# Scores and row maxima in fp32r, two heads in the two row halves of the array, with the product of probabilities and V between the two maximum units

### What is the reference?

```python
q = (x @ w_q).reshape(bs, seq, 32, 16).transpose(0, 2, 1, 3)
k = (x @ w_k).reshape(bs, seq, 8, 16).transpose(0, 2, 1, 3)     # v likewise; k, v repeated 4 times
scores = jnp.einsum('bhqd,bhkd->bhqk', q, k) / jnp.sqrt(jnp.float32(16))
weights = jax.nn.softmax(scores, axis=-1)
o = jnp.einsum('bhqk,bhkd->bhqd', weights, v)
...
x = x + attention(layernorm(x))
x = x + ffn(layernorm(x))       # down(silu(gate(x)) * up(x)), each w + b @ a
```

### Which lines change?

q and k are kept as two fp32r parts in place of three bfloat16 parts. One head contracts over 48 rows (three combinations of parts) instead of 96, plus two rows of the maximum instead of three. The two heads of a pair stand in partitions 0 to 63 and 64 to 127 of q and of a doubled k. Beside each score product stands the product of a maximum unit of the other head. The product of probabilities and V goes behind the second score of a step instead of its end. The three score banks are used in rotation over all scores. The transposed maximum goes through a score bank, and GpSimd splits it into two parts after the transpose instead of three before it.

```diff
-Q_PARTS = (0, 0, 1, 0, 1, 2)
-K_PARTS = (0, 1, 0, 2, 1, 0)
+Q_PARTS = (0, 1, 0)
+K_PARTS = (0, 0, 1)
 QROWS = HD * len(Q_PARTS)
-KROWS = QROWS + PARTS
-SBANK = (4, 5, 6, 4)
+KROWS = QROWS + SPLIT          # SPLIT = 2
+HALF = P // 2
+SBANKS = 3
+def tile_of(unit):
+    return 1 - unit % 2, unit // 2
+def score_bank(r, s):
+    return 4 + (4 * (r % TURN) + s) % SBANKS
+def score_behind(r, s):
+    first = r % TURN == 0
+    return {0: 1, 1: 1, 2: 4}[s] if first and s < 3 else 2
...
-        qaug = [at(f"qaug{i}", [P, 2, SEQ], BF16) for i in range(2)]
-        kaug = [at("kaug0", [P, SEQ], BF16)]
+        qaug = [at(f"qaug{i}", [P, SEQ], F32R) for i in range(2)]
+        kaug = [at("kaug0", [P, SEQ], F32R)]
...
     # projections, ScalarE and VectorE
-                    a.wait_ge(s_res, n + 1)
-                    a.activation(qp[m % 2][:, 1, :], res[n % 2][:, :], ACT.Copy).then_inc(s_q2, 1)
-                    v.tensor_tensor(res[n % 2][:, :], bank[(4, 5, 6, 7, 4)[m]], qp[m % 2][:, 0, :], ALU.subtract)\
+                    v.tensor_tensor(qp[m % 2][:, 1, :], bank[(4, 5, 6, 7, 4)[m]], qp[m % 2][:, 0, :], ALU.subtract)\
                         .then_inc(s_res, 1)
-                    v.wait_ge(s_q2, n + 1)
-                    v.tensor_tensor(qp[m % 2][:, 2, :], res[n % 2][:, :], qp[m % 2][:, 1, :], ALU.subtract)\
-                        .then_inc(s_q3, 1)
...
     # maximum unit, TensorE
-                head, qt = unit // KT, unit % KT
+                head, qt = tile_of(unit)
+                rows = slice(HALF * head, HALF * head + QROWS)
                 ins = pe.matmul(maxslot[q][:, half * 512:(half + 1) * 512],
-                                qaug[pair % 4][0:QROWS, head, qt * P:(qt + 1) * P],
-                                kaug[pair // 2 % 2][0:QROWS, half * 512:(half + 1) * 512],
+                                qaug[pair % 4][rows, qt * P:(qt + 1) * P],
+                                kaug[pair // 2 % 2][rows, half * 512:(half + 1) * 512],
                                 start=True, stop=True)
...
     # score, TensorE
-                if s == 3:
-                    pe.wait_ge(s_exp, 4 * t + 1)
-                elif not isinstance(i, int) or t > 0:
-                    pe.wait_ge(s_exp, 4 * t - (0, 2, 1)[s])
+                if 4 * r + s >= SBANKS or not isinstance(i, int) or i > 0:
+                    pe.wait_ge(s_exp, 4 * t + s - score_behind(r, s))
+                if s == 1 and kt == (T_STEP + 1) % KT and not (isinstance(i, int) and i == TURNS - 1 and r > TURN - KT):
+                    pe.wait_ge(s_mrows, 4 * i + (r - 1) // KT + 2)
                 head, half = s // 2, s % 2
-                pe.matmul(bank[SBANK[s]], kaug[pair // 2 % 2][0:KROWS, kt * P:(kt + 1) * P],
-                          qaug[pair % 4][0:KROWS, head, half * CHUNK:(half + 1) * CHUNK],
+                rows = slice(HALF * head, HALF * head + KROWS)
+                pe.matmul(bank[score_bank(r, s)], kaug[pair // 2 % 2][rows, kt * P:(kt + 1) * P],
+                          qaug[pair % 4][rows, half * CHUNK:(half + 1) * CHUNK],
                           start=True, stop=True).then_inc(s_score, 1)
...
             def step(i, r, with_pv=True, units=2, turned=True, pieces=()):
-                behind_turn = r % KT == (T_STEP + 1) % KT and r > 0
                 for s in range(4):
                     score(i, r, s)
-                    if units and not (behind_turn and s == 0):
-                        if behind_turn and s == 1:
-                            max_unit(i, r, 0, 0)
+                    if units:
                         max_unit(i, r, s // 2, s % 2)
                     if s < len(pieces):
                         project_first(pieces[s])
-                if with_pv:
-                    pv(i, r - 1)
+                    if with_pv and s == 1:
+                        pv(i, r - 1)
                 if r % KT == T_STEP and turned:
                     turn_max(i, r)
```

More of the change, by code:

```diff
@@ L46 @@
 T_BEHIND = 30
-T_STEP = 5
-PARTS = 3
-Q_PARTS = (0, 0, 1, 0, 1, 2)
-K_PARTS = (0, 1, 0, 2, 1, 0)
+T_STEP = 4
+PARTS = 4
+SPLIT = 2
+Q_PARTS = (0, 1, 0)
+K_PARTS = (0, 0, 1)
 QROWS = HD * len(Q_PARTS)
-KROWS = QROWS + PARTS
-SBANK = (4, 5, 6, 4)
+KROWS = QROWS + SPLIT
+HALF = P // 2
+SBANKS = 3
 PVBANK = 7
@@ L62, in unit_of, with column_of, split_rows @@
     return 2 * (r + LEAD) + q
+def tile_of(unit):
+    return 1 - unit % 2, unit // 2
+def column_of(unit):
+    head, qt = tile_of(unit)
+    return head * KT + qt
+def score_bank(r, s):
[3 more added lines that the diff above has]
+    return {0: 1, 1: 1, 2: 4}[s] if first and s < 3 else 2
+def split_rows(t):
+    parts, rows, n = t.shape
+    return t.rearrange("t r n -> (t r n)").bitcast(F32).rearrange("(t r n) -> t r n", t=SPLIT, r=rows)
 def build(nc, x, w_q, w_k, w_v, w_o, w_ffn, lora_a, lora_b, qs, ks, os_, rs, x2s, out):
@@ L105, in build @@
         zl = [at("zl0", [P, DT, CHUNK], F32R)]
-        qp = [at(f"qp{i}", [P, PARTS, CHUNK], BF16) for i in range(2)]
         wp_hi = at("wp_hi", [P, DT, D + 2 * KVD], F32R)
         wp_lo = at("wp_lo", [P, DT, D + 2 * KVD], F32R)
-        res = [at("res0", [P, CHUNK], F32)]
+        qp = [at(f"qp{i}", [P, SPLIT, CHUNK], F32R) for i in range(2)]
         assert cursor[0] <= R3
+        region(R3 - 4 * PIECE)
+        stage = [at("stage0", [P, PIECE], F32)]
         region(R3)
@@ L114, in build @@
         ident = at("ident", [P, P], F32)
-        ident_b = at("ident_b", [P, P], BF16)
         stats = at("stats", [P, CT, 6], F32)
@@ L125, in build @@
         RQ = cursor[0]
-        qaug = [at(f"qaug{i}", [P, 2, SEQ], BF16) for i in range(2)]
-        kaug = [at("kaug0", [P, SEQ], BF16)]
+        qaug = [at(f"qaug{i}", [P, SEQ], F32R) for i in range(2)]
+        kaug = [at("kaug0", [P, SEQ], F32R)]
         v_cur = [at("v_cur0", [P, KT, 32], F32)]
         ZROWS = cursor[0]
-        stage = [at(f"stage{i}", [P, PIECE], F32) for i in range(2)]
+        mturned = at("mturned", [MAXUNITS, P], F32)
+        ones = at("ones", [MAXUNITS, P], F32)
+        mrows = [[at(f"mrows{i}_{part}", [MAXUNITS, P], F32R) for part in range(SPLIT)] for i in range(2)]
+        assert cursor[0] <= R4 + 4 * (2 * DT * CHUNK + CT * D)
         cursor[0] = R4 + 4 * (2 * DT * CHUNK + CT * D)
-        qaug += [at(f"qaug{i}", [P, 2, SEQ], BF16) for i in range(2, 4)]
-        kaug += [at("kaug1", [P, SEQ], BF16)]
+        qaug += [at(f"qaug{i}", [P, SEQ], F32R) for i in range(2, 4)]
+        kaug += [at("kaug1", [P, SEQ], F32R)]
         v_cur += [at("v_cur1", [P, KT, 32], F32)]
@@ L138, in build @@
         o_raw = [at(f"o_raw{i}", [P, CHUNK], F32) for i in range(2)]
+        stage += [at("stage1", [P, PIECE], F32)]
         cursor[0] = max(cursor[0], RP + 4 * (LORA_A_COLS + LORA_B_COLS))
[L140 to L145, removed]
+        negmax = [at(f"negmax{i}", [P, P], F32) for i in range(2)]
         region(RP)
@@ L194, in build @@
         s_proj = sem("projected")
[L195 to L198, removed]
+        s_q1 = sem("qk_hi")
+        s_res = sem("qk_lo")
         s_vev = sem("v_kept")
@@ L214, in build @@
         s_mrows = sem("max_turned_kept")
-        s_pp = sem("max_split_steps")
-        s_split = sem("max_split")
+        s_mhi = sem("max_rows_hi")
+        s_split = sem("max_rows_split")
         s_mrow = [sem(f"max_rows{i}") for i in range(2)]
@@ L314, in build, with turn_bank @@
         LORA_KEPT = [sum(by_dve(n) == by for n in range(LORA_TILES)) for by in (False, True)]
+        q_split = split_rows(qs)
+        k_split = split_rows(ks)
         def slot(i, part):
             return bank[4 + 2 * i + part]
+        def turn_bank(r):
+            return maxslot[0] if r < 0 else bank[score_bank(r + 1, 1)]
         block = ctx.enter_context(nc.Block())
@@ L358, in load_q @@
                 row = (4 * i + r) * 2 * HD
[L359 to L362, removed]
+                for head in range(2):
+                    for s, part in enumerate(Q_PARTS):
+                        at = HALF * head + HD * s
+                        sp.dma_start(qaug[r % 4][at:at + HD, :].bitcast(F32),
+                                     q_split[part, bass.ds(row + HD * head, HD), :]).then_inc(s_q[r % 4], 16)
             def load_k(i, r):
                 row = (2 * i + r) * HD
-                for s, part in enumerate(K_PARTS):
-                    sp.dma_start(kaug[r % 2][HD * s:HD * (s + 1), :], ks[part, bass.ds(row, HD), :])\
-                      .then_inc(s_k[r % 2], 16)
+                for head in range(2):
+                    for s, part in enumerate(K_PARTS):
+                        at = HALF * head + HD * s
+                        sp.dma_start(kaug[r % 2][at:at + HD, :].bitcast(F32), k_split[part, bass.ds(row, HD), :])\
+                          .then_inc(s_k[r % 2], 16)
             for j in range(CT):
@@ L380, in _ @@
                 for m in range(5):
[L381 to L384, removed]
+                    sp.wait_ge(s_res, 5 * c + m + 1)
```

(113 more changed lines are left out.)

3 lines of the change are left out of this document (removed).

### What does the profiler show before the change?

One profiled execution on the slowest core, in us unless ns is written; L12 is line 12 of the kernel. 1 busy time (PEld: TensorE's weight loads), 2 busy tenths in 40 slices (PEclk: granted clock), 3 DMA queues, 4 the chain that ended last, 5 costly groups with the idle time before them and its releaser, 6 DMA issues.

```text
span 1311.5 us, 20443 instructions
## 1 busy us (share of the span) xinstructions
PE 1257.8 (96%) x6499; PEld 638.4 (49%) x6499; DVE 812.7 (62%) x842; ACT 690.1 (53%) x1316; POOL 216.8 (17%) x317
## 2 busy tenths in 40 slices
PE   6399999999999999999999999988999999999998
PEld 5287432222222232232232232234888887888886
DVE  7767888888788788888888888853123124113312
ACT  2243777777777777777777777755202212212111
POOL 5700111212112121121212112130300300200000
PEclk9699999999999999999999999999999999999999
DMA  9233111121111111111121111123101201400200
GB/s 203 80 129 114 47 44 50 36 65 31 56 44 39 56 35 56 39 49 51 30 64 36 49 44 43 43 90 115 57 32 61 100 0 52 141 0 32 64 0 33
DMA packets 51270, 75.70 MB, mean 58 GB/s; under 512 B 12672, under 2 KB 21376, under 8 KB 50560
## 3 DMA queue, kind: packets, MB, share of 16 engines
q1 hardware_dynamic: 51200, 74.89, 19.0%
HBM read 49.56 MB, written 24.90 MB: 57 GB/s over the span
## 4 chain that ended last, share of the span: by engine, by line
PE 88%; DVE 4%; ACT 3%; DMA 2%; issue 2%; SPq 0%; ACTq 0%; DVEq 0%
PE psum L1191 18%; PE psum L1177 18%; PE psum L1078 16%; PE psum L1047 12%; PE psum L1049 12%; PE psum L1048 12%; ACT probs L741 1%; DVE qp L888 1%; DMA den<-inverted_sums 1%; DMA q_parts<-qp 1%; DMA w_raw<-w_q 1%; PE psum L1117 1%; PE psum L1251 0%; DVE negmax L856 0%; PE psum L1093 0%
## 5 line engine op out<-in xcount | busy, mean ns | idle before, releaser
L856 DVE TENSOR_REDUCE negmax<-psum 128x1 f32<-128x1024 f32 x500 | 589.9, 1220 | 130.5 <-PE psum L1078 130.3
L741 ACT ACTIVATE probs<-psum 128x512 f32<-128x512 f32 x1024 | 530.5, 602 | 158.6 <-PE psum L1177 158.5
L1177 PE MATMUL psum<-qaug,kaug 99*128 99x512 bf16 x1024 | 384.0, 382 | 10.3 <-ACT probs L741 9.0
L1078 PE MATMUL psum<-kaug,qaug 96*128 96x512 bf16 x1024 | 380.2, 380 | 1.7 <-DVE negmax L856 1.7
L1191 PE MATMUL psum<-probs,v_cur 128*32 128x512 f32 x2048 | 272.7, 605 | 0.1
L1177 PEld LDWEIGHTS psum<-qaug,kaug 99*128 99x128 bf16 x1024 | 98.1, 98 | 297.8 <-ACT probs L741 205.8
L986 DVE TENSOR_TENSOR act<-psum,act 128x512 f32<-128x512 f32 (+1 forms) x44 | 30.4, 691 | 237.5 <-ACT act L789 237.5
L789 ACT ACTIVATE act<-psum 128x512 f32<-128x512 f32 (+1 forms) x44 | 26.3, 598 | 267.7 <-PE psum L1049 267.7
L1078 PEld LDWEIGHTS psum<-kaug,qaug 96*128 96x128 bf16 x1024 | 96.1, 98 | 100.1 <-ACT mturned L669 12.9
L1047 PE MATMUL psum<-z2h,w_hi 128*128 128x512 f32 (+1 forms) x352 | 139.0, 395 | 1.6 <-DVE z2l L1013 1.6
L1049 PE MATMUL psum<-z2l,w_hi 128*128 128x512 f32 (+1 forms) x352 | 138.8, 394 | 0.0
(11 more groups left out here) (103 smaller groups left out, 1007.7 us busy)
## 6 DMA issues: line engine op xcount, KB each, us to landing
qaug<-q_parts SPq DMA_DIRECT2D x192, 64.0 KB, 2.1
stage<-w_ffn SPq DMA_DIRECT2D x32, 260.0 KB, 2.8
o_sums<-o_raw SPq DMA_DIRECT2D x32, 256.0 KB, 2.1
q_parts<-qp SPq DMA_DIRECT2D x16, 384.0 KB, 2.6
xin<-x SPq DMA_DIRECT2D x16, 256.0 KB, 4.4
o_in<-o_sums SPq DMA_DIRECT2D x16, 256.0 KB
den<-inverted_sums SPq DMA_DIRECT2D x16, 256.0 KB
xz<-x SPq DMA_DIRECT2D x4, 1024.0 KB, 7.9
```

The source lines that it names most:

```text
L741: a.activation(probs[(r % 2) * 4 + s][:, :], bank[SBANK[s]], ACT.Exp, scale=SCALE)\
L856: v.tensor_reduce(negmax[pair % 2][:, unit:unit + 1], maxslot[q], AX_X, ALU.max, negate=True).then_inc(s_mred, 1)
L1078: ins = pe.matmul(maxslot[q][:, half * 512:(half + 1) * 512], qaug[pair % 4][0:QROWS, head, qt * P:(qt + 1) * P], kaug[pair // 2 % 2][0:QR ...
L1177: pe.matmul(bank[SBANK[s]], kaug[pair // 2 % 2][0:KROWS, kt * P:(kt + 1) * P], qaug[pair % 4][0:KROWS, head, half * CHUNK:(half + 1) * CHUNK],
```

### How long did it take before?

| what | value |
|---|---|
| median of 3 runs (lowest to highest) | 1313.66 us (1310.59 to 1314.36) |
| profiled execution, span | 1311.5 us |
| granted TensorE clock, mean | 0.988 of full |
| busy: PE, PEld | 1257.8 us (96%), 638.4 us (49%) |
| busy: DVE, ACT, POOL | 812.7 us (62%), 690.1 us (53%), 216.8 us (17%) |
| 105 to 860 us (755 us, attention): PE, PEld | 745.69 us, 234.38 us |
| 105 to 860 us: DVE, ACT | 620.78 us, 552.62 us |

### What was expected?

TensorE's order of work set attention's 2.85 us step before; after, a ring through V and the exponentials, about 2.6 us. 1314 - 62 (some 245 steps) - 10 (prologue) gives 1241 us, between 1195 and 1295 us.

### Faster or slower?

The kernel now needs 1.4% more time.

The changed kernel took 1332.45 us (median of 4 runs, 1327.9 to 1336.61) beside 1312.12 us before: a ratio of 1.0145, 95% interval 1.0109 to 1.0181. It is slower by 1.45%; 1241 us was predicted, between 1195 and 1295 us.

What follows compares the result with a forecast made beforehand.

Steps and rivals of the forecast that it cites:

- attention steps shorter by 0.25 us: Attention: a step falls from 2.85 us to about 2.6 us, 62 us over some 245 steps with maximum units.
- a shorter prologue: Prologue: one rounding fewer on ScalarE and one subtraction fewer on VectorE per projected tile, an estimated 10 us.
- The packing: Attention on TensorE: if products in different row halves run side by side, eight need at best four slots, about 0.9 us.
- bound of 1.5 us for eight loads: Attention on TensorE: fp32r weight loads of 0.19 us, one every 0.23 us; without overlap a step is about 2.5 us.
- The ring: Attention step: last exponential, V 0.99 us, score 0.43 us, two exponentials 1.04 us; about 2.6 us with handovers, an estimate.
- The way to the other side: Attention: halves don't overlap, V adds a 0.10 us restart, step 0.2 us longer; about 1350 us; slower had chance 0.11.

### Why was the prediction wrong?

The forecast was 1241 us, 72 us less, from attention steps shorter by 0.25 us (62 us) and a shorter prologue (10 us). The kernel came out 20 us slower instead.

**Main cause.** Two things decided the outcome. The place of the product of probabilities and V in the middle of a step kept the gain of the packing out of attention: with V put back at the end, and nothing else altered, the kernel took 1289.9 us, 42.6 us less and 1.7% faster than before the change. And the last 12 steps of attention, 45.5 us before, take 62.4 us, which V at the end does not mend (64.5 us). The first seven of attention's eight turns (a turn is 32 steps, four pairs of heads) stood at 647.4 us against 647.3 us, with V at the end at 608.6 us, so the second loss was left over as the result.

**The packing, right.** The forecast took it that products in different row halves run side by side. They do: a score and its neighbour start at the same instant, 405.78 us, each with its own weight load at that instant, so the forecast's bound of 1.5 us for eight loads one after another did not apply. The Trainium skill says so in "TensorE: Matmul & The Clock Gate", Part 3, on packing small matmuls: products in different row groups overlap with starts nearly together. By that section, the trace agrees. With the pairs put into the same half, the eight steps of a pair of heads took 23.74 us in place of 22.45 us at full clock.

**The ring, right for a plain step only.** The forecast had V in the middle as a ring of about 2.6 us: last exponential, V 0.99 us, a score 0.43 us, two exponentials 1.04 us. Measured, a plain step is 2.67 us, but through other links: one exponential, that of the third score, 0.60 us, which frees a score bank; the second score of the next step, which waits for that bank, 0.50 us; V, 1.05 us; the third score, 0.44 us. One exponential too many stood against one score too few, so the size came out near in part by luck. The step of the forecast that failed is the one after it: 2.6 us was multiplied by all 245 steps. ScalarE is in the ring, so other work of its own can lengthen a step. Once in eight steps it copies a finished o out of PSUM, 0.60 us: that step takes 3.14 us. Once in eight the transposed maximum passes through a score bank: that step and the next take 3.14 and 2.82 us, and their chain holds the transposing product, 0.33 us, and one more score, 0.42 us. This is 0.47 + 0.47 + 0.15 = 1.1 us for eight steps, beside a saving of 8 x 0.18 = 1.4 us. With the copy of o given to VectorE for half of the pairs, their step fell from 3.14 to 2.67 us, the other half stayed at 3.14 us, and the kernel took 1320.6 us; for the maximum no such run was made. Before the change TensorE set the pace, and ScalarE's 0.8 us of idle time in a step hid both but for 0.17 us: a pair took 22.97 us, eight plain steps are 22.80 us.

A turn of 32 steps shows the whole: 83 us were forecast (32 x 2.6); 85 us is what the plain step gives; four pairs with 1.1 us each add 4.4 us, and the first steps of a turn 1.5 us; 91.6 us was measured, 92.7 us before. Over seven turns the clock took back these gains of about 1 us each.

**The clock, left out.** The forecast kept TensorE at full clock. The granted clock was at its lower level, 1.2 GHz, for 23.6 us of the first seven turns, for 26.1 us of the last 12 steps and for 8.0 us of the FFN; in these stages the kernel before had none. Two turns with 6.8 and 10.2 us of it took 94.5 and 95.2 us where undisturbed ones took 91.5 us in the mean: 3.0 and 3.7 us lost. For the last steps the price was not isolated: it is at most half of 26.1 us, 13 us. Each stretch of the two turns began some 10 us after the turn's start, where two steps take 6.6 to 7.1 us and TensorE waits, 1.33 us in one and 0.91 us in the other. A turn that kept its clock has a wait of 1.57 us there, and the kernel before one of up to 1.08 us, with steps of 3.8 to 4.1 us, so why the clock fell in these two stays open. A product of 48 rows, doubled in the gap that TensorE has in each step, did not help (1341.6 us, 34.1 us at half clock in the seven turns), nor did one of 128 rows (1376.8 us).

**The last 12 steps.** Scores of 50 rows alternate there with products over all rows. The forecast gave this no price. In the chain of waits both sides of such a change take 0.43 us, against 0.23 us before; 16 pieces of the output projection with two changes each make about 6 us, an estimate. The Trainium skill has this in "TensorEngine Tiling (Array Packing)", Key Properties: changing the tiling mode drains the engine. By that section, the trace agrees, with 0.2 us for a change. The rest of the 17 us is the clock and a wait of 4.23 us for the normalized output, 2.8 us in two waits before; their shares were not separated.

**The way to the other side, wrong in its reason.** The forecast said that a loss would come from halves that do not overlap. They overlap, and the loss came all the same.

**The prologue.** It was to give 10 us, an estimate for which the forecast named no row. It gave 3.4 us to the first exponential, with 17 us at half clock just ahead of it, which the kernel before does not have there; over the whole prologue the two differ little, 34.4 us at half clock against 30.7 us before. What kept the rest was not separated.

### What carries over to other kernels?

When a faster engine stops setting the pace, draw the ring that will set it, and price each rare job of the engines on it; here a copy of 0.60 us cost 0.47 us, and it and the passage of the maximum cost 1.1 of the 1.4 us that eight plain steps gave. The place of a long product among short ones is part of that ring, and its place is worth trying apart from the packing: one line moved made 42.6 us here. Price packing into row halves together with its changes to full-row products and with the granted clock of the stages where the halves are not both in use.

### What did the runs show of the hardware?

The granted clock stayed at its lower level while TensorE hardly paused. With the kernel before cut to 32 and 35 rows a product, with the same number of products, columns and waits, TensorE was busy for 20.00 of 20 us at a clock of 0.50; the clock stood there for 1519 us on end, and the kernel took 2132 us. With the changed kernel's pairs in the same half, one product of 48 or 50 rows at a time, a window of 60 us had 59.83 us of work at 0.50. The falls into the long stretches came just behind waits of 1.0 to 1.3 us, which the changed kernel and the kernel before have too where they kept their clock (1.57 and 1.08 us). In the first of these two kernels nothing but the rows of the products was changed. Why the clock falls at one such wait and not at another is not shown, and a full-row product added to each step of the changed kernel did not keep it up (1376.8 us). The Trainium skill, "TensorE: Matmul & The Clock Gate", Part 1, says that the gate goes by how busy the engine has been. By the profile's busy time alone these two runs do not follow that, and the measurement decides.

From a product over all 128 rows to the half-row product behind it 0.43 us passed, and as much from a half-row product to a full-row one behind it, where products in a run of their kind start 0.23 us apart.
